# A graph convolution with layer norm on one core: the normalisation moves from GpSimd to ScalarE, the product with A takes whole row tiles, and TensorE follows a new order

### Which function is being tuned?

```python
Ws = 0.5 * (W + swapaxes(W, -1, -2))        # W: (8, 2048, 2048)
A = sigmoid(U @ U.T)
K = Ws * A[None, :, :]
deg = maximum(K.sum(axis=-1), 1e-12)
d = rsqrt(deg)
K = K * d[:, :, None] * d[:, None, :]
y = w_scale * einsum('bnm,bmc->bnc', K, x)
z = x + y
out = (z - mean(z)) / sqrt(var(z) + 1e-5)    # over the 64 channels
```

### What was edited?

GpSimd's two operations a batch are gone: ScalarE takes the squares with the mean as its bias, and normalises in place with one operation a row tile, from a shift (minus mean times reciprocal deviation) that VectorE makes. The product with A takes a whole row tile instead of a piece (16 operations a batch, not 24). The steps of d come in two bursts a block, two steps and then five. TensorE's order is one list in which each block's turns follow its own chunks, within a batch. W may be asked for up to 4 pieces ahead of the transposed W. U is loaded in four parts, and of the 40 outer products for A, 32 come before the first batch and 8 behind two chunks of it.

```diff
@@ -56,11 +56,10 @@
         [(2, c) for c in range(1, S)] + [(3, c) for c in range(S)],
         [(3, c) for c in range(1, S)],
     ]
-    CHUNK_BASE = [sum(len(CHUNKS[i]) for i in range(I)) for I in range(S)]
     NCH = sum(len(c) for c in CHUNKS)
 
     def chunk_at(b, I, J, c):
-        return b * NCH + CHUNK_BASE[I] + CHUNKS[I].index((J, c))
+        return b * NCH + CHUNK_ORDER.index((I, J, c))
 
 
     TURNS = [[(r, m) for r in range(S) for m in range(2)] if I == 0 else [(r, m) for m in range(2) for r in range(S)]
@@ -71,23 +70,36 @@
         return b * NTURNS + I * 2 * S + TURNS[I].index((r, m))
 
 
-    STAGES = [
-        [("chunk", 3), ("turn", 2), ("chunk", 3), ("turn", 2), ("chunk", 2), ("turn", 2), ("chunk", 3), ("turn", 2),
-         ("chunk", 4)],
-        [("y", 1), ("turn", 2), ("y", 1), ("chunk", 3), ("turn", 2), ("chunk", 4), ("turn", 2), ("chunk", 4), ("turn", 2)],
-        [("turn", 1), ("chunk", 3), ("turn", 3), ("chunk", 4), ("turn", 4)],
-        [("chunk", 3), ("turn", 8)],
-    ]
-
-
-    CHAIN = [("scale", I, k) for I in range(S) for k in range(7)]
-    SCALE_AT = {0: (0, 10), 1: (0, 18), 2: (1, 0), 3: (1, 3)}
-    RESIDUAL_AT = 16
-    NORM_AT = 7
+
+    ORDER = [("chunk", 0, 9), ("turn", 0, 2), ("chunk", 0, 2), ("turn", 0, 2), ("chunk", 0, 2), ("turn", 0, 2),
+             ("chunk", 0, 2), ("turn", 0, 2), ("chunk", 1, 7), ("turn", 1, 2), ("chunk", 1, 2), ("turn", 1, 2),
+             ("chunk", 1, 2), ("chunk", 2, 3), ("turn", 1, 2), ("chunk", 2, 2), ("turn", 1, 1),
+             ("chunk", 2, 2), ("chunk", 3, 3), ("turn", 1, 1), ("turn", 2, 8), ("turn", 3, 6), ("y", 0, 1), ("turn", 3, 2), ("y", 1, 1)]
+    left = [list(chunks) for chunks in CHUNKS]
+    CHUNK_ORDER = [(I, *left[I].pop(0)) for kind, I, n in ORDER if kind == "chunk" for _ in range(n)]
+
+    ROWS_TURNED = [max(n for n, k in enumerate(CHUNK_ORDER) if k[1] == J) for J in range(S)]
+
+    LAST_CHUNK = [max(n for n, k in enumerate(CHUNK_ORDER) if k[0] == I) for I in range(S)]
+
+    SQUARES_AFTER = [CHUNK_ORDER[n] for n in sorted(LAST_CHUNK)]
+
+
+    LEAD = 4
+
+    SCALE_AT = {0: (0, 9), 1: (0, 18), 2: (1, 0), 3: (1, 2)}
+    RESIDUAL_AT = 12
+    NORM_AT = 4
+
+
+    EARLY = 32
+    LATE = (3, 4)
 
     PACKED = [sum((c1 - c0) * P for _, _, c0, c1 in PIECES[:p]) for p in range(NP + 1)]
 
-    def packed(of, b, p):
+    def packed(of, g):
+
+        b, p = g // NP, g % NP
         return of[b, PACKED[p]:PACKED[p + 1]].rearrange("(p q) -> p q", p=P)
 
     ctx = ExitStack()
...
@@ -195,17 +215,24 @@
         @block.sync
         def _(sp):
             sp.dma_start(wsc[:, :], w_scale.partition_broadcast(P)).then_inc(s_in, 16)
-            for b in range(B):
-                for p, (t, _, c0, c1) in enumerate(PIECES):
-                    I, r = t // S, t % S
-                    g = b * NP + p
-                    if b:
-
-                        sp.wait_ge(product_done, turn_at(b - 1, I, r, 1) + 1)
-                    sp.dma_start(row_piece(p), packed(adj, b, p)).then_inc(piece_in[p], 16)
-                    if RING_FREE[g]:
-                        sp.wait_ge(sum_done, RING_FREE[g])
-                    sp.dma_start(ring_piece(g), packed(adj_t, b, p)).then_inc(piece_in[p], 16)
+            def load_w(g):
+                b, t = g // NP, PIECES[g % NP][0]
+                if b:
+
+                    sp.wait_ge(product_done, turn_at(b - 1, t // S, t % S, 1) + 1)
+                    if t < S:
+
+                        sp.wait_ge(kt_ready, LAST_CHUNK[t // S] + (b - 1) * NCH + 1)
+                sp.dma_start(row_piece(g % NP), packed(adj, g)).then_inc(piece_in[g % NP], 16)
+
+            ahead = 0
+            for g in range(B * NP):
+                while ahead < B * NP and ahead <= g + min(LEAD, g // S):
+                    load_w(ahead)
+                    ahead += 1
+                if RING_FREE[g]:
+                    sp.wait_ge(sum_done, RING_FREE[g])
+                sp.dma_start(ring_piece(g), packed(adj_t, g)).then_inc(piece_in[g % NP], 16)
             for h in range(2):
                 sp.wait_ge(last_done, h + 1)
                 sp.dma_start(out[B - 1, :, h * NT * C // 2:(h + 1) * NT * C // 2],
...
@@ -219,14 +246,17 @@
             def outer(k):
                 t, q0, n = OUTER[k]
                 g = k % S
-                if k >= S:
+                if t == 0:
+
+                    pe.wait_ge(u_in[k], 16)
+                else:
                     pe.wait_ge(a_ready, k - S + 1)
                 nc.tensor.matmul(outer_bank[g][:, 0:n], UT[32 * g:32 * g + R, t * P:(t + 1) * P],
                                  UT[32 * g:32 * g + R, q0:q0 + n], start=True, stop=True).then_inc(uu_ready, 1)
 
             def turn_tiles(b, I, J, c):
                 g = chunk_at(b, I, J, c)
-                pe.wait_ge(k_up, b * NP + BLOCK_PIECES[I])
+                pe.wait_ge(k_up, b * NT + (I + 1) * S)
                 if g >= S:
                     pe.wait_ge(k_low, g - S + 1)
                 for r in range(turned(I, J, c)[1]):
@@ -242,9 +272,7 @@
                     else:
                         pe.wait_ge(a_ready, NO)
 
-                pe.wait_ge(k_low, chunk_at(b, I, I, S - 1) + 1)
-                if 2 * m < I:
-                    pe.wait_ge(k_low, chunk_at(b, min(I - 1, 2 * m + 1), I, S - 1) + 1)
+                pe.wait_ge(k_low, b * NCH + ROWS_TURNED[I] + 1)
                 for h in range(2):
                     last = nc.tensor.matmul(acc[h * C:(h + 1) * C, m * SQ:(m + 1) * SQ], xs[:, I * S + r, :],
                                             moving(I, 2 * m + h, r), start=(I == 0 and r == 0),
@@ -260,30 +288,23 @@
                                                yT[:, m, q * P:(q + 1) * P], ident[:, :])
                 last.then_inc(y_ready, 1)
 
-            def stage(b, I):
-                chunks = [(b, I, J, c) for J, c in CHUNKS[I]] if b < B else []
-                bt, It = (b, I - 1) if I else (b - 1, S - 1)
-                turns = [(bt, It, r, m) for r, m in TURNS[It]] if bt >= 0 else []
-                ys = [(b - 1, 0), (b - 1, 1)] if b else []
-                for kind, n in STAGES[I]:
-                    for _ in range(n):
-                        if kind == "chunk" and chunks:
-                            turn_tiles(*chunks.pop(0))
-                        elif kind == "turn" and turns:
-                            product(*turns.pop(0))
-                        elif kind == "y" and ys:
-                            transpose_y(*ys.pop(0))
-
-            pe.wait_ge(u_in, 16)
-            for k in range(NO):
+            for k in range(EARLY):
                 outer(k)
             pe.wait_ge(ident_ready, 1)
             for b in range(B):
-                for I in range(S):
-                    stage(b, I)
-            stage(B, 0)
-            for m in range(2):
-                transpose_y(B - 1, m)
+                chunks = list(CHUNK_ORDER)
+                turns = [list(TURNS[I]) for I in range(S)]
+                for kind, I, n in ORDER:
+                    for _ in range(n):
+                        if kind == "chunk":
+                            turn_tiles(b, *chunks.pop(0))
+                            if b == 0 and NCH - 1 - len(chunks) in LATE:
+                                for k in late_outer(NCH - 1 - len(chunks)):
+                                    outer(k)
+                        elif kind == "turn":
+                            product(b, I, *turns[I].pop(0))
+                        else:
+                            transpose_y(b, I)
 
         @block.vector
         def _(dve):
...
@@ -295,13 +316,12 @@
                 dve.wait_ge(piece_in[p], 32 * (b + 1))
                 nc.vector.tensor_tensor(row_piece(p), row_piece(p), ring_piece(b * NP + p), ALU.add).then_inc(sum_done, 1)
 
-            def times_a(b, p):
-                t, k, _, _ = PIECES[p]
-                dve.wait_ge(sum_done, b * NP + p + 1)
+            def times_a(b, t):
+                dve.wait_ge(sum_done, b * NP + LAST_PIECE[t] + 1)
                 if b == 0:
-                    dve.wait_ge(a_ready, A_READY[p])
-                nc.vector.scalar_tensor_tensor(row_piece(p), row_piece(p), 1.0, a_piece(p), ALU.mult, ALU.mult,
-                                               accum_out=part[:, t, k:k + 1]).then_inc(k_up, 1)
+                    dve.wait_ge(a_ready, A_READY[t])
+                nc.vector.scalar_tensor_tensor(row(t), row(t), 1.0, a_row(t), ALU.mult, ALU.mult,
+                                               accum_out=part[:, t, 0:1]).then_inc(k_up, 1)
 
             def rsqrt_step(k, square, root_in, to, cols, done, step, at):
                 r, n = inv[:, cols], nwt[:, cols]
@@ -320,8 +340,8 @@
             def scale_step(b, I, k):
                 cols, at = slice(I * S, (I + 1) * S), 5 * (S * b + I)
                 if k == 0:
-                    dve.wait_ge(k_up, b * NP + BLOCK_PIECES[I])
-                    dve.wait_ge(k_low, chunk_at(b, I, I, S - 1) + 1)
```

(143 more changed lines are left out.)

### What did one profiled run look like?

The page is one execution under the profiler, slowest core; times in us unless marked ns, Lnnn a source line. Parts: engine busy times, 40 slices in busy tenths (PEclk is TensorE's granted clock), DMA queues, the critical chain, the costliest instruction groups (busy, mean ns, idle before and its releaser), DMA issues.

```text
span 498.8 us, 7452 instructions
## 1 busy us (share of the span) xinstructions
PE 416.4 (83%) x2128; PEld 200.5 (40%) x2128; DVE 418.7 (84%) x1136; ACT 225.8 (45%) x931; POOL 34.7 (7%) x20
## 2 busy tenths in 40 slices
PE   2996978997899689987899688997899688997950
PEld 1664432543245333543245332543245332543320
DVE  0798879898999979997999979997899979993225
ACT  2677431553446343552446342652536343652532
POOL 0000000010010101010010101010010101010100
PEclk9999998998899899997899898997899998997995
DMA  7999989988899799897999799997999799860011
GB/s 279 405 388 390 340 296 389 386 309 314 302 380 320 292 373 387 309 338 276 341 383 310 299 368 380 332 346 263 353 382 316 291 370 398 312 226 1 0 43 43
DMA packets 58071, 152.54 MB, mean 306 GB/s; under 512 B 6576, under 2 KB 12720, under 8 KB 57904
## 3 DMA queue, kind: packets, MB, share of 16 engines
q1 hardware_dynamic: 55728, 143.16, 78.0%
q10 hardware_dynamic: 2304, 8.91, 4.5%
HBM read 147.85 MB, written 4.19 MB: 305 GB/s over the span
## 4 chain that ended last, share of the span: by engine, by line
DVE 46%; PE 31%; issue 9%; DMA 8%; ACT 5%; DVEq 0%
DVE K L296 18%; PE acc L249 17%; DVE K L303 16%; PE psM L233 8%; DMA L<-in_adj_t_dram 6%; DVE xz L348 5%; ACT low L438 4%; PE acc L224 3%; PE psY L224 2%; DMA low<-in_u_t_dram 2%; DVE xs L340 2%; ACT psY L468 1%; DVE nwt L312 1%; DVE inv L309 1%; PE psY L259 1%
## 5 line engine op out<-in xcount | busy, mean ns | idle before, releaser
L249 PE MATMUL acc<-K,xs 128*64 128x512 f32 x640 | 193.3, 619 | 3.5 <-issue 2.0
L303 DVE SCALAR_TENSOR_TENSOR K<-K,A 128x1024 f32<-128x1024 f32 (+4 forms) x192 | 195.7, 1022 | 0.0
L296 DVE TENSOR_TENSOR K<-K,L 128x1024 f32<-128x1024 f32 (+4 forms) x192 | 173.8, 908 | 15.8 <-DMA L<-in_adj_t_dram 15.4
L249 PE MATMUL acc<-low,xs 128*64 128x512 f32 x384 | 143.3, 697 | 43.9 <-DVE xs L340 43.9
L438 ACT ACTIVATE low<-psM 128x512 f32<-128x512 f32 x192 | 112.2, 596 | 96.6 <-PE psM L233 96.6
L233 PEld LDWEIGHTS psM<-ident,K 128*128 128x128 f32 x960 | 108.3, 145 | 76.2 <-issue 45.5
L233 PE MATMUL psM<-ident,K 128*128 128x128 f32 x960 | 129.4, 285 | 7.9 <-DVE K L303 6.4
L249 PEld LDWEIGHTS acc<-low,xs 128*64 128x64 f32 x384 | 35.9, 155 | 116.1 <-issue 63.4
L438 ACT ACTIVATE K<-psM 128x128 f32<-128x128 f32 (+2 forms) x96 | 36.1, 383 | 97.1 <-PE psM L233 96.4
L249 PEld LDWEIGHTS acc<-K,xs 128*64 128x64 f32 x640 | 49.7, 140 | 62.5 <-issue 59.1
L438 ACT ACTIVATION_READ_ACCUMULATOR low<-psM 128x1 f32 x192 | 39.1, 204 | 0.0
(11 more groups left out here) (37 smaller groups left out, 145.3 us busy)
## 6 DMA issues: line engine op xcount, KB each, us to landing
K<-in_adj_dram SPq DMA_DIRECT2D x40, 448.0 KB, 6.2
L<-in_adj_t_dram SPq DMA_DIRECT2D x40, 448.0 KB, 5.6
K<-in_adj_dram SPq DMA_DIRECT2D x32, 512.0 KB, 5.9
L<-in_adj_t_dram SPq DMA_DIRECT2D x32, 512.0 KB, 4.6
K<-in_adj_dram SPq DMA_DIRECT2D x40, 384.0 KB, 5.1
L<-in_adj_t_dram SPq DMA_DIRECT2D x40, 384.0 KB, 5.6
K<-in_adj_dram SPq DMA_DIRECT2D x40, 320.0 KB, 5.7
L<-in_adj_t_dram SPq DMA_DIRECT2D x40, 320.0 KB, 5.9
```

The lines of the kernel that those rows point to most:

```text
L249: last = nc.tensor.matmul(acc[h * C:(h + 1) * C, m * SQ:(m + 1) * SQ], xs[:, I * S + r, :], moving(I, 2 * m + h, r), start=(I == 0 and r = ...
L296: nc.vector.tensor_tensor(row_piece(p), row_piece(p), ring_piece(b * NP + p), ALU.add).then_inc(sum_done, 1)
L303: nc.vector.scalar_tensor_tensor(row_piece(p), row_piece(p), 1.0, a_piece(p), ALU.mult, ALU.mult, accum_out=part[:, t, k:k + 1]).then_inc( ...
```

### What were the times without the change?

| | |
|---|---|
| time, median of 3 (range) | 495.61 us (494.9 to 497.82) |
| profiled execution: its time, its span | 501.52 us, 498.8 us |
| TensorE busy | 416.4 us (83%) |
| VectorE busy | 418.7 us (84%) |
| ScalarE busy | 225.8 us (45%) |
| GpSimd busy | 34.7 us (7%) |
| mean granted TensorE clock | 0.929 |
| DMA, mean over the span | 306 GB/s |

### Did it help?

The kernel now needs 2.7% more time.

The changed kernel took 511.14 us, the median of four runs (508.05 to 512.11), against 496.72 us for the kernel before beside it: a ratio of 1.0273, 95% interval 1.0201 to 1.0345. It is slower by 2.7%. The profiled execution took 511.69 us, its span is 509.4 us.

A forecast was written before the change was run, and what follows sets the result against it. VectorE was taken to carry the steady stretch, busy 54.4 of 60 us. From 495.6 us, 22 for seven batches, 2 at the start and 2 at the end came off: 469.6, predicted 469 us, range 456 to 485.

The forecast's parts named there:

- seven steady batches: The steady stretch: 53.2 us a batch expected, 3.2 us less, 7 x 3.2 = 22 us in all.
- GpSimd's interference: VectorE's products with A, stretched 1.7 to 1.8 us while GpSimd runs; removing 13 such stretches saves 24 us.
- From VectorE's time to the batch: Steady batches: VectorE alone gains 4.2 us a batch; 3.2 us arrives, as TensorE needs about 50 us a batch.
- Whole rows: Product with A on VectorE: eight starts and accumulator reads fewer a batch, 1.1 us a batch, 9 us in all.
- Start and end: Start: U in four parts and 32 outer products first, 2 us; end: block 1's turns moved forward, about 2 us.
- ScalarE's added 24 us: ScalarE: 112 more operations of 0.2 us, 24 us on 226 busy, said to be off the path.
- the turns moved forward: End of the run: block 1's turns on TensorE come earlier, saving about 2 us.
- The bursts: VectorE's small steps: gaps between dependent steps give back perhaps 0.5 us a batch.
- its strongest way to being wrong: VectorE waits for diagonal turns and root while TensorE finishes the old batch: 4.5 us a batch, 500 us; slower 0.05.
- the clock would sink as TensorE got denser: TensorE in the steady batches: its granted clock of 0.91 may sink as it gets denser; no size given.

### Why was the prediction wrong?

The prediction was 469 us, 26 us less than before: 22 from seven steady batches and 2 each from the start and the end. Measured were 14.4 us more. The steady batches gained nothing (56.3 us each, before and after), and start and end lost 8.7 us in the profiled executions.

**GpSimd's interference, right in kind.** The prediction took 24 us off VectorE because products with A stretched by 1.8 us while GpSimd ran. With the normalisation moved to ScalarE and nothing else changed, those products fell from 23.7 to 20.4 us a batch, 3.2 instead of the 3.7 assumed, and the kernel took 485.5 us against 498.5, ratio 0.975. The Trainium skill, "GPSIMD Engine Reference", section "8. Key points", says that GpSimd shares its SBUF interfaces with VectorE and contends with VectorE instructions that have two SBUF inputs; the trace agrees, 2.79 us for 896 columns beside GpSimd and 1.08 without it.

**From VectorE's time to the batch, too much.** Of 4.2 us a batch off VectorE the prediction let 3.2 arrive. By the moved normalisation alone 2.0 us did (56.3 to 54.4 in four steady batches), and some of that may be TensorE's clock, which stood at the half for 8.3 to 8.9 us of each batch before and then for 0 to 3.4. VectorE, ScalarE and TensorE hand each block round in a fixed order, and a microsecond saved on one turns partly into a wait for another. It was not the queue: with the loads of W left out as well, half its bytes, a batch went only from 54.3 to 53.5 us. Whole rows, priced at 1.1 us a batch, saved 0.7 us of VectorE's time, and nothing of it arrived: 511.2 us with pieces, 511.1 with rows.

**Start and end, forecast as gains of 2 us each, were losses: 11.1 us.** The first sum began 3.9 us sooner, but VectorE then stood 6.2 us for block 0's root, which ScalarE reached only after the late sigmoids and a table load of 1.28 us. At the end sixteen normalising operations, 5.4 us from first to last, stood ahead of the last squares. With both put back and all else as changed the kernel took 500.1 us instead of 511.1. The prediction counted ScalarE's added 24 us as off the path by the engine's busy share (45%); it looked at no place where the new operations stand in ScalarE's order. ScalarE's busy time rose by 46 us besides: the new operations last 0.43 us each, not 0.2, and the squares with a bias 0.31 where they took 0.21. The gains themselves did not show either. With all sigmoids ahead again the first sum still began 3.8 us sooner (10.02 us), but the first batch's rows ended at 62.3 us, in the kernel before at 61.8. The end then took 41.3 us instead of 46.0; but in TensorE's old order it took 43.2 us with the normalisation moved and 41.4 with bursts as well, so the turns moved forward show no gain of their own.

**The bursts, the term most mis-sized, as far as the old order shows.** The prediction priced the bursts, in which the steps of d stand directly behind one another, at 0.5 us a batch of gaps between dependent steps. In the changed kernel's own trace the small steps take 1.4 us a batch more than before (5.9 against 4.5). In the old order of TensorE, on top of the moved normalisation, bursts alone cost 15.4 us (485.5 to 500.9), 2.5 us a steady batch. The steps themselves take 1.1 us of these, since each dependent step starts 0.2 us after the last where a sum or a product had hidden part of that. The larger part is the order of things: scaled x of the last block comes 4.6 us sooner after the batch's end, TensorE runs out of work for 6.4 us in one piece, its granted clock falls to half, the next batch's first chunks with their turns take 1.8 us longer (8.9 us against 7.1), and VectorE stands for the root. The prediction had this loop as its strongest way to being wrong, and put 4.5 us a batch to it, but gave it a small chance, and saw TensorE too busy in it where TensorE stood idle. It feared that the clock would sink as TensorE got denser; it sank where TensorE stood idle, and was highest in the faster kernel (0.974 over the span with the normalisation moved alone, against 0.929 before, 0.936 in the changed kernel and 0.928 with the bursts).

**The cause of the measured time.** The largest loss that a run shows in the changed kernel itself is 11.1 us, from where the late sigmoids of the first batch and the last normalisation stand in ScalarE's order: with these two put back it takes 500.1 us, within 1% of the kernel before. The runs show too that the moved normalisation alone is worth -13.0 us (485.5 against 498.5). So the rest of the change, which is bursts, TensorE's new order, whole rows, W ahead, and the residual, the steps and the squares at other places, takes back 14.6 us (485.5 to 500.1). The bursts' 15.4 us in the old order would fill that, if they cost as much in the new one. W ahead alone (508.9 us without it) and whole rows alone (511.2 without them) show nothing beyond 2.3 us. (The three steps add up to +12.7, by the 498.5 us that the kernel before took beside them; beside the changed kernel it took 496.7.)

**What stays open.** That the bursts cost in the new order what they cost in the old is argued, not shown, and the traces speak in part against it. Of the old order's signs the changed kernel has the longer small steps alone. Against the kernel with the normalisation moved alone, VectorE's waits for the root and for mirrors fell there (2.6 to 1.2 us a batch), and those for L, the transposed W, rose (1.9 to 4.7). TensorE stands idle for 2.2 to 3.4 us ahead of block 1's turns, not for 6.4 ahead of block 0's chunks. Its clock is at the half for 3.4 to 10.2 us a batch, but so it was before the change, for 8.3 to 8.9. When W was no longer asked for ahead, the waits for L fell to 2.1 us, waits for mirrors rose from 0.3 to 2.9, and a batch stayed at 56.1. TensorE's new order, in which block 1's turns and the chunks behind them wait for scaled x within the batch, is therefore as likely a cause of the 14.6 us; it was not tried by itself. The run that was to take the bursts out of the new order also put the root of the variance behind TensorE's last turns and took 603.9 us, 9.4 us a batch of it by a wait that it made itself.

Some of the prediction's sums are off, none enough to matter: 13 x 1.8 is 23.4 (24 was taken), 2 x 1.8 is 3.6 (3.7), 112 x 0.2 is 22 (24), 56.7 less 3.2 is 53.5 (53.2), and 4.5 us a batch is 31.5 in seven, more than the 26 that it was to cancel.

### What carries over to other kernels?

An engine that takes its work in order is judged by what stands ahead of the one result that somebody waits for, not by its busy share; look at that place in the first and last round as well. An interference that the trace shows can be taken away alone, and should be measured alone before other parts are added. Where several engines hand blocks round, making one result earlier can gather the idle time of another engine into one piece; with the bursts in the old order that was 6.4 us of TensorE's, and the clock stood at the half for 7 us, the last 4 of them work.

### What did the runs show of the hardware that was not expected?

- One idle time of TensorE of 6.4 us went with a granted clock of 0.50 (1.2 GHz) for about 7 us; two of 3.4 and 2.0 us with 7 us of work between them, at the same place in the kernel without bursts, left it at 1.00. The length of the idle time does not decide it alone: in the kernel before the clock fell to the half at the end of one of 2.1 us (183.4 to 185.4 us) and stayed there for 3.4 us (window; busy us of PE, PEld, DVE, ACT, POOL; clock, DMA share, GB/s):

```profile
185.20:188.60 3.40, 3.17 (x8) 1.01 (x10) 3.33 (x9) 2.90 (x25) 0.00 (x0) 0.51 0.96 359
```

- DMA engines with a busy share of 0.94 were not the limit: at a share of 0.59 a batch was only 0.8 us shorter.
- A normalising activation of 128 x 64 with scale and bias read from a tile took 0.43 us, a square with such a bias 0.31 us, one without 0.21 us.
